# Layer 0's attention written out without a loop: mask and shift in row tiles, both tiles' maxima split and turned together, norms by ScalarE

### Which function is being tuned?

```python
x = x + jnp.tanh(g_xattn[0]) * _L0_xattn_ref(_layernorm(x, axis=-1), ctx_1024, ctx_1024, WQ, WK, WV, WO)
# _L0_xattn_ref, 16 heads of 64, 256 queries and 64 keys per batch:
q = jnp.einsum('bsd,hde->bhse', Q, WQ);  k = jnp.einsum('btd,hde->bhte', K, WK);  v = jnp.einsum('btd,hde->bhte', V, WV)
scores = jnp.einsum('bhse,bhte->bhst', q, k) * scale
scores = jnp.where(tril((256, 64)), scores, -jnp.inf)
wei = jax.nn.softmax(scores, axis=-1)
out = jnp.einsum('bhst,bhte->bhse', wei, v);  return concat_heads(out) @ WO
```

### Which lines change?

Layer 0's attention no longer loops: all 16 turns are written out on each engine, with waits against constants. Within a turn:

- The mask of tile 0: the two scores of tile 0 come first, then the two mask matmuls together, one from rows 0 to 63 and one from rows 64 to 127 of `causal` and `negI` (so `causal` is loaded twice).
- The shift: the four matmuls contract over 16 rows each, which start at partitions 0, 32, 64 and 96, one for each bank. `spread8`, eight copies of an 8-row table, takes the place of `spread3`.
- The maxima: one reduction of 1024 elements for each tile instead of two of 512, then one split for both tiles (two instructions instead of four) and one transpose for both.
- The transposed maxima come ahead of `weighted(1, 0)` instead of behind it, and the shift ahead of `weighted(1, 1)`.
- The values use the context directly (no copy by VectorE), bank 5 first; only bank 4's wait for the residual.
- ScalarE normalises (one activation with scale and bias for each tile, L1143 of the changed kernel) instead of VectorE. VectorE makes the bias once and releases ScalarE by `ready`. ScalarE loads the table of the exponential ahead of its first norm. The one-element activation in every turn is gone.
- The statistics of both tiles of a batch are taken one turn later.
- SyncE issues eight more small DMAs (`spread8`) and one more for `causal`, and one less (`spread3`), all of them ahead of x, `wblk`, `deltas` and the rest of the small ones.

The diff, cut to its core:

```diff
             for dst, src in ((head_of, "head_of"), (tg, "gates"), (ident, "ident"), (identb, "identb"), (tri, "tri"),
                              (onesb, "onesb")):
                 sp.dma_start(dst[:, :], A[src]).then_inc(dma_const, 16)
             for half in range(2):
+                sp.dma_start(causal[T * half:T * half + T, :], A["causal"]).then_inc(dma_const, 16)
                 sp.dma_start(negI[64 * half:64 * half + 64, :], A["negI"][:, 0:HT // 2]).then_inc(dma_const, 16)
             for r in range(4):
                 for part in range(2):
+                    at = 32 * r + 8 * part
+                    sp.dma_start(spread8[at:at + 8, :], A["spread3"][0:8, 0:HT // 2]).then_inc(dma_const, 16)
...
+                def first_tile(b):
+                    for h in range(2):
+                        score(b, 0, h)
+                    for h in range(2):
+                        rows_h = slice(64 * h, 64 * h + 64)
+                        mm = nc.tensor.matmul(bank[h][:, :], causal[rows_h, :], negI[rows_h, :], start=False, stop=True)
+                    mm.then_inc(s.scores, 1)
+                def maxima_transpose(b):
+                    pe.wait_ge(s.xT_evac, min(b + 2, B))
+                    pe.wait_ge(s.nmax, b + 1)
+                    nc.tensor.transpose(bank[6][:, S:S + 64].bitcast(bf16), msplit[:, 0], identb[:, :]).then_inc(s.nmT, 1)
                 def shift(b):
                     pe.wait_ge(s.nmT_evac, b + 1)
-                    for j in range(2):
-                        for h in range(2):
-                            mm = nc.tensor.matmul(bank[2 * j + h][:, :], nsplitT[:, j], spread3[0:2 * H, h * 512:(h + 1) * 512],
-                                                  start=False, stop=True, skip_group_check=True)
-                        mm.then_inc(s.shifted, 1)
+                    for n in range(4):
+                        rows_n = slice(32 * n, 32 * n + 16)
+                        mm = nc.tensor.matmul(bank[n][:, :], msplitT[rows_n, 0:128], spread8[rows_n, :],
+                                              start=False, stop=True, skip_group_check=True)
+                    mm.then_inc(s.shifted, 1)
...
+                def norms(b):
+                    if b:
+                        act.wait_ge(s.xT, b)
+                    for j in range(2):
+                        t = 2 * b + j
+                        ins = nc.scalar.activation(xn[:, 0, j], x[:, t], ACT.Identity, bias=lnt[:, 2, t:t + 1],
+                                                   scale=rstd[:, t:t + 1])
+                    ins.then_inc(s.xn, 1)
...
+                nc.scalar.activation(warm[:, 0:1], tg[0:1, 0:1], ACT.Exp)
+                act.wait_ge(s.ready, 1)
+                norms(0)
                 feature_evac(0)
+                norms(1)
                 act.wait_ge(s.scores, 2)
                 feature_evac(1)
                 maxima_evac(0)
-                exponentials(0)
-                evacuations(0)
-                exponentials(1)
-                with act.Fori(1, B - 2) as b:
-                    evacuations(b)
-                    exponentials(b + 1)
...
+                    turned_evac(b, 0)
+                    turned_evac(b, 1)
+                    if b + 2 < B:
+                        feature_evac(b + 2)
+                    turned_evac(b, 2)
+                    if b + 1 < B:
+                        maxima_evac(b + 1)
+                    turned_evac(b, 3)
...
+                for b in range(B):
+                    normalised(b, 0)
+                    normalised(b, 1)
+                    if b:
+                        token_statistics(2 * b - 2, 2)
+                    if b + 1 < B:
+                        maxima(b + 1)
+                        split(b + 1)
                     for j in range(2):
                         dve.wait_ge(s.o, 2 * b + j + 1)
-                        residual(0, 2 * b + j, bank[7 - 3 * j][:, 0:128], s.o_read, 2 * b + j + 1)
+                        residual(0, 2 * b + j, bank[7 - 3 * j][:, 0:128], s.o_read, 2 * b + j + 1, statistics=False)
+                token_statistics(NT - 2, 2)
```

More of the change, by code:

```diff
@@ new lines, in weighted @@
+                def weighted(j, half):
+                    for c in range(4):
+                        k = 4 * half + c
+                        mm = nc.tensor.matmul(bank[7 - 3 * j][:, 0:128], probsT[:, j, k * 128:(k + 1) * 128], vals[:, k],
+                                              start=(k == 0), stop=(k == 7))
+                    return mm
+                to_features(0)
+                first_tile(0)
+                score(0, 1, 0)
+                score(0, 1, 1).then_inc(s.scores, 1)
@@ L454, in turn @@
+                to_features(1)
+                maxima_transpose(0)
+                shift(0)
+                for b in range(B):
+                    values(b)
+                    if b + 1 < B:
+                        first_tile(b + 1)
+                        score(b + 1, 1, 0)
                     pe.wait_ge(s.v_evac, 2 * b + 2)
@@ L1778, in turn @@
+                nc.vector.drain().then_inc(s.ready, 1)
+                maxima(0)
+                split(0)
+                for b in range(B):
+                    normalised(b, 0)
+                    normalised(b, 1)
+                    if b:
+                        token_statistics(2 * b - 2, 2)
+                    if b + 1 < B:
                         maxima(b + 1)
+                        split(b + 1)
                     for j in range(2):
                         dve.wait_ge(s.o, 2 * b + j + 1)
-                        residual(0, 2 * b + j, bank[7 - 3 * j][:, 0:128], s.o_read, 2 * b + j + 1)
@@ L2377, in _ @@
             fold_weights()
[L2378 removed]
+            dve.wait_ge(dma_const, 26 * 16)
             dve.wait_ge(dma_blk, 16)
```

191 lines of the change are left out of this document (63 added, 128 removed).

### What did one profiled run look like?

One profiled execution on the slowest core, in us unless ns is written; L12 is line 12 of the kernel. 1 busy time (PEld: TensorE's weight loads), 2 busy tenths in 40 slices (PEclk: granted clock), 3 DMA queues, 4 the chain that ended last, 5 costly groups with the idle time before them and its releaser, 6 DMA issues.

```text
span 1319.9 us, 18361 instructions
## 1 busy us (share of the span) xinstructions
PE 1099.0 (83%) x6318; PEld 655.7 (50%) x6318; DVE 783.2 (59%) x2275; ACT 437.0 (33%) x811; POOL 354.0 (27%) x390
## 2 busy tenths in 40 slices
PE   7889999988769986897997899999698785099970
PEld 5355656555534444533774566666254443066650
DVE  3677777778736665774574565565368655433335
ACT  1344444440024333363123233332245433032220
POOL 0130000000241172410224112100423454436661
PEclk9989999995569996699799899999799886599995
DMA  6090000030000002000002235323000001251017
GB/s 170 24 341 0 0 0 0 0 72 8 0 1 1 2 1 102 1 0 1 0 1 65 65 81 108 72 66 65 1 1 15 21 31 33 76 137 32 31 39 199
DMA packets 51833, 61.55 MB, mean 47 GB/s; under 512 B 6008, under 2 KB 38812, under 8 KB 50802
## 3 DMA queue, kind: packets, MB, share of 16 engines
q1 hardware_dynamic: 47154, 52.18, 15.3%
q0 software_dynamic: 4608, 8.44, 2.0%
HBM read 40.34 MB, written 21.31 MB: 47 GB/s over the span
## 4 chain that ended last, share of the span: by engine, by line
PE 51%; issue 27%; DVE 12%; DMA 3%; ACT 3%; another core or an unknown queue 1%; POOL 1%; SPq 0%; DVEq 0%; POOLq 0%
PE bank L999 5%; PE bank L402 5%; PE bank L450 4%; PE bank L1061 4%; PE bank L1013 4%; DVE nmax L1800 3%; PE bank L527 3%; PE bank L431 2%; PE bank L384 2%; PE bank L443 2%; DMA big_a<-gates 2%; PE bank L1072 2%; DVE x L2372 1%; PE bank L421 1%
## 5 line engine op out<-in xcount | busy, mean ns | idle before, releaser
L999 PE MATMUL bank<-big_b 128*128 128x512 f32 x288 | 139.6, 610 | 0.0
L1800 DVE TENSOR_REDUCE nmax<-bank 128x16 f32<-128x1024 f32 x64 | 78.4, 1224 | 66.1 <-PE bank L532 30.4
L1485 POOL TENSOR_SCALAR xn<-x,mean,rstd 128x128 f32<-128x128 f32 x64 | 50.4, 797 | 218.8 <-PE bank L509 115.7
L1643 POOL DMA_INDIRECT expert_outs<-big_a,big_b x80 | 77.7, 972 | 67.3 <-DVE big_a L2350 45.4
L1013 PEld LDWEIGHTS bank<-big_b,att 128*128 128x128 f32 (+1 forms) x576 | 73.5, 194 | 33.4 <-issue 19.3
L2271 DVE TENSOR_TENSOR att<-att,bank 128x512 f32<-128x512 f32 (+1 forms) x72 | 49.3, 684 | 68.8 <-PE bank L1013 64.2
L1393 ACT ACTIVATE att<-bank 128x512 f32<-128x512 f32 (+1 forms) x72 | 42.9, 596 | 141.7 <-PE bank L999 141.3
L1013 PE MATMUL bank<-big_b,att 128*128 128x128 f32 (+1 forms) x576 | 78.8, 281 | 6.3 <-DVE x L1733 3.8
L1630 POOL DMA_INDIRECT expert_rows<-big_a,big_b x64 | 63.2, 988 | 77.2 <-issue 35.7
L1733 DVE SCALAR_TENSOR_TENSOR x<-bank,tg,x 128x128 f32 (+4 forms) x80 | 42.9, 537 | 57.7 <-PE bank L450 33.7
L1061 PE MATMUL bank<-big_b 128*128 128x512 f32 (+1 forms) x192 | 74.6, 532 | 0.0
(11 more groups left out here) (385 smaller groups left out, 2246.7 us busy)
## 6 DMA issues: line engine op xcount, KB each, us to landing
big_a<-gates SPq DMA_DIRECT2D x14, 1024.0 KB, 9.5
expert_rows<-big_b SPq DMA_DIRECT2D x1, 5160.0 KB, 19.8
expert_outs<-big_b SPq DMA_DIRECT2D x1, 4096.0 KB, 32.3
big_a<-expert_outs SPq DMA_DIRECT2D x8, 512.0 KB, 6.8
big_a<-expert_rows SPq DMA_DIRECT2D x1, 2580.0 KB
x<-in_x SPq DMA_DIRECT2D x1, 2048.0 KB, 10.5
big_a<-in_mask SPq DMA_DIRECT2D x2, 1024.0 KB, 11.7
big_b<-in_w_in SPq DMA_DIRECT2D x1, 2048.0 KB, 8.0
```

Of the source, the lines that this page charges most:

```text
L999: mm = nc.tensor.matmul(bank[2 * (n % 3) + k][:, :], w13[:, k, c * 128:(c + 1) * 128], xnT_all[:, g * GW:(g + 1) * GW], start=True, stop=True)
L1485: ins = nc.gpsimd.tensor_scalar(xn[:, b % 2, j], x[:, t], mean[:, t:t + 1], rstd[:, t:t + 1], SUB, MUL)
L1643: nc.gpsimd.indirect_dma_start(outs3, bass.IndirectOffsetOnAxis(numbers3[:, ex, i:i + 1].bitcast(u32), 0), xs[:, ex, i, 0:D], None, bounds ...
L1800: nc.vector.tensor_reduce(nmax[:, j], psum[:, 2048:3072].rearrange("p (h t) -> p h t", t=T), AX.X, MAX, negate=True).then_inc(s.free, 1)
```

### How fast was the old version?

| | |
|---|---|
| median of 3 runs | 1326.98 us |
| profiled execution | 1322.07 us, of which the span of the trace is 1319.9 us |
| busy over the span | PE 83%, DVE 59%, ACT 33%, POOL 27% |
| mean granted TensorE clock | 0.886 |
| layer 0's attention | from about 58.7 us to 285.3 us |
| one turn of its loop | 13.45 us |

### What happened to the run time?

Run time went down by 1.5%.

The changed kernel takes 1306.51 us (median of 4 runs, 1301.97 to 1311.03), the kernel before 1327.33 us in the same comparison (4 runs, 1324.25 to 1334.44). The ratio is 0.9849, 95% interval 0.9812 to 0.9886: faster by 1.5%. The prediction said 1308.3. The profiled execution after is 1307.13 us (span 1305.3) against 1322.07 (1319.9): 14.9 less. The prediction was 18.7 less: the medians differ by 20.8 and the traced pair by 14.9, so it lies between them, and that 1308.3 comes so near the median is in part luck (see the end of the account).

What follows compares the result with a forecast made beforehand. TensorE alone was taken to bound the 13.45 us turn. Fifteen turns -18.8, attention start -1.2, program start +1.3, end nil: -18.7 us, from 1326.98 to a median of 1308.3; 8-in-10 range 1302 to 1320.

Steps and rivals of the forecast that it cites:

- TensorE per turn, 1.25 us: Layer 0's attention loop: masks save 0.51, maxima's transposes 0.11, shift 0.63, so a turn falls from 13.45 to 12.20 us.
- if they ran one after the other, 0.20 saved: Lower bound for the two masks in a turn: run serially they cost 0.62 us, saving 0.20 instead of 0.51.
- The moved weighting groups bring as many changes from float32 to bfloat16 and back as before, and cost nothing: TensorE's weighting groups around transpose and shift in each turn: the new order adds 0 us.
- VectorE's loop, 0.5 us to spare: Loop of waits through VectorE in a turn: 11.7 us against TensorE's 12.20, so TensorE still decides.
- The first two rivals: VectorE's loop decides at the single transpose: turn 12.8, total 1317 us (chance 0.13); or turn 14.0, 1335 us (0.04).
- Row tiles that do not overlap: Rival for masks and shift: tiles run one after another, 0.31 us saved per turn, total 1322 us; chance 0.08.
- Start of the attention, -1.2: Up to the first shift: norms and table 2.35 us later, won back by mask and VectorE; shift faster; net -1.2 us.
- the first scores at the lower level too: Bound for the attention's start: first scores also at TensorE's lower clock level, +1 us instead of -1.2.
- Start of the program, +1.3: Extra small DMAs issue x and the rest 2.9 us later; part is hidden, cost taken as 1.3, bounds 0 and 2.9.
- there is no slack: From DMAs through ScalarE and VectorE's first copy to TensorE's matmul: every us of lateness is one us at the end.
- End, nil: End of attention: last exponentials 0.45 us earlier, 0.2 let through by the residual; two statistics cost 0.2; net nil.
- that sign of being wrong: Stages from the attention's end to the program's end: the prediction is wrong if they change by more than 3 us.

Runs made afterwards that it cites:

- experiment 2: The kernel before, loops kept, with only the two masks moved behind both scores and put into two halves of the rows: 1312.72 us against 1327.46.
- experiment 3: The changed kernel with both masks computed from the same rows 0 to 63: 1304.84 us, a turn of 12.40 us against 12.19.
- experiment 4: The changed kernel with the shift as four matmuls over all 128 rows, tables zero outside their 16: 1307.82 us, a turn of 12.53 against 12.19.
- experiment 5: The changed kernel with the maxima's transpose and the shift one weighting group later, as before the change: 1310.82 us against 1328.67 for the kernel before.
- experiment 10: The changed kernel with transpose and shift in their old, later places, except in turn 14: 1301.10 us, a turn of 12.00.
- Experiment 6: The changed kernel with one unused VectorE reduction of about 1.2 us ahead of the maxima in turns 0 to 14: 1315.56 us, a turn of 13.00.
- the combination: The changed kernel with batch 0's norms on VectorE, table load later, small DMAs last, old transpose and shift places except turn 14: median 1301.91 us, ratio 0.9825.
- experiment 9: The changed kernel with the twenty small DMAs for masks and shifts issued behind all others: 1304.26 us against 1322.35 for the kernel before.
- experiment 12: The changed kernel itself run again, unaltered: median 1306.14 us of 6 runs, ratio 0.987 to the kernel before.

### Why was the prediction right, step by step?

- **TensorE per turn, 1.25 us:** right, 1.26. The masks are right in size, 0.52 for 0.51 (experiments 2 and 3), though two row tiles at once give only 0.21 of it; the rest comes with having one place instead of two. The bound "if they ran one after the other, 0.20 saved" was too low: 0.30 is saved even then.
- **"The moved weighting groups bring as many changes from float32 to bfloat16 and back as before, and cost nothing":** wrong, and hidden by another term. What counts most beside a group is the change between the whole array and tiles (0.20 in experiment 4; with a bfloat16 shift over the whole array the group ahead costs 0.95 instead of 0.89, so 0.06 is left for everything else, the type included). Before, the shift (32 rows) stood next to the values; now it stands between two whole-array groups, and costs 0.19 more per turn (experiments 5 and 10). The sum still came out because the transposes saved more than the 0.11 that I gave them: the two old ones, 32 columns wide, cost 0.22 and made the group ahead 0.99 instead of 0.89; the new one, over the whole array, costs 0.05 and nothing ahead. Transposes, shift and both weighting groups went from 3.26 to 2.51 together, -0.75, for -0.74 predicted. The shift gave 0.64 (0.63 predicted), the transposes 0.27 (0.11), and the groups took back 0.16 (0): two errors of 0.16, of opposite sign. That these two met is luck. The gain of the transposes is read from the rows alone; no experiment changed only them.
- **VectorE's loop, 0.5 us to spare:** right. Experiment 6 measures 0.43. The first two rivals, a turn of 12.8 or more, fall with the turn of 12.19 in which TensorE never waits. Row tiles that do not overlap fall by experiments 3 and 4.
- **Start of the attention, -1.2:** the mis-sized term. It is +0.8 (1.6 less the 0.8 of the next point). The norms and the table cost 2.37, as predicted (2.35); the shift gave 1.28 (1.2) and the mask 0.54 (0.5). There are two misses. One is the clock, +1.40, which the prediction named only as a bound ("the first scores at the lower level too"). The other is VectorE's chain, which gave 1.1 instead of 1.8: the split that is gone had stood between the two reductions, and without it VectorE waits 0.68 us for TensorE's scores of the second tile, a wait that the prediction does not have. The stretched split instructions are no miss: the prediction put them at about 1.05, and they lasted 1.08 and 1.05. The clue was there: the row of the late shift showed the lower pace after one stall, and the change added a stall of 3.05 us ahead of heavier work.
- **Start of the program, +1.3:** +0.8, between the bounds. SyncE issues x 2.6 later (2.9 predicted), but its `deltas` come only 0.4 later: most of the lateness is hidden, in a stretch in which the DMA engines are busy in both kernels. The step from there to TensorE, "there is no slack", is wrong: in the combination VectorE's first copy starts 2.2 us sooner and G's matmuls end no sooner. What sets them is the pace of the first ones. G's matmuls start at 23.0 to 23.4 us in all fourteen traces, and at first their weight loads last 0.34 us and stand 0.85 apart; then they last 0.19 and stand 0.43 apart. Here are the first fast ones, before and after:

```profile
26.63 0.19 PEld L384 LDWEIGHTS bank<-ctxT,big_b 128*128 128x128 f32 x1 [0.40 <-issue]
```
```profile
28.24 0.19 PEld L384 LDWEIGHTS bank<-ctxT,big_b 128*128 128x128 f32 x1 [0.36 <-issue]
```

A step that comes 1.61 us later costs half of that at half the pace, 0.80, and the keys start 0.76 later. The same holds in every trace: half the time of the first fast load, plus 39.9 to 40.1 us, is where the keys start, whenever `deltas` came (22.7 to 25.8). So no trace shows TensorE's start set by the DMAs' arrival. A step by half is that of the two clock levels, but the column of the granted clock reads 1.00 on both sides, so the cause is not shown. In the three traces with the old DMA order the step comes at 26.5 to 27.2 and the keys at 53.2 to 53.6, in the nine with the new one at 27.5 to 30.0 and 53.8 to 55.0, in experiment 9 and in the combination at 26.5 and 28.4. So the order may matter for it; by which way, these runs leave open.
- **End, nil, and the stages behind:** the end is nil, and both its terms are as predicted: the last sums start 0.24 earlier relative to the values, and the statistics cost 0.20 more. The stages behind cost 2.6 us in this pair of traces, within the 3 that the prediction allowed, but experiment 12 shows the same kernel 7.1 us apart there, so that sign of being wrong could not be read from one pair. Of the 4.1 us from -18.7 to the -14.6 of the spans, 2.6 are these stages and cannot be told from scatter; the other 1.5 is the start.

So the time was right for mostly the right reasons: the loop by its own sum, with two errors that cancelled, and the start off by 1.5 us. That the median, 1306.51, lies only 1.8 from the forecast owes something to luck: without the scatter of the stages behind, the traces of the attention give 17.2 us less (268.06 instead of 285.30), not 18.7.

### What carries over to other kernels?

Count, beside each tiled matmul, how often TensorE goes from the whole array to tiles and back, rather than the changes of type: a shift of 16 rows put next to another tiled group is 0.19 us a turn cheaper than the same one between whole-array groups. A stall ahead of heavy work on TensorE can cost that work's clock too (3.05 us of idleness and 1.4 us of slower scores here): keep the first norm off the engine that has to load a table first. And an order that saves time in a loop may be paid for at its end, where a different place for the last turn keeps most of it (1.9 of 3.0 us here, with an end as short as before).

### What did the runs show of the hardware that I had not expected?

- Two 64-row masks from the same rows cost 0.53 us, in two halves 0.32, and two single ones in separate places 0.31 each, plus 0.20 on the score ahead of each.
- Getting `deltas` 2.7 us sooner did not bring the attention forward: in experiment 9 the 0.85 us by which layer 1's keys started sooner was lost in a longer time at the lower clock (3.71 us for two scores, 3.32 in the changed kernel, 1.92 at full pace).
- Idle time cost the clock in one place and not in another: behind 2.29 us of it, ahead of the last transposes of experiment 5, the granted clock fell to 0.50, and behind 1.54 us, at the same place in the changed kernel, it stayed at 1.00.
- VectorE's cast of 128x32 lasts 0.18 us in the loop, and 0.28, 0.52 and 1.08 us in three traces at the start. GpSimd is busy beside it there (1.91 of each 2 us, and not at all in the loop), and I take that for the cause, but no run leaves GpSimd's work out.
